# Attention front in two-batch pieces, input biases as rows, and one product slot per turn

## The edit

The front is cut into three pieces, batches 0 to 1, 2 to 3 and 4 to 7. Only the first two pieces' queries and keys are projected ahead of turn 0; self keys, self values and values of the first half move into turns 0 to 2. Four input biases are loaded as four rows of one tile, turned into columns by a PE transpose, and copied by DVE. The second half's and the weights' products take one slot a turn, at turns 3 to 5 and then 7, 9, 11, 13 and 15; the window biases' product moves to turn 16. On GpSimd the subtraction that makes `sshift` is left out, and DVE does it after its shift; ScalarE no longer makes any of the masked queries `Qv`. The normalisation of a batch starts and ends in one turn (turn 2b + 6), first on DVE's list, where its two PE transposes stood in two turns before. The first `tau` loads are issued earlier. The list `order` of the PSUM jobs follows.

```diff
         LAG_SCORES, LAG_VALUES = 3, 4
         batch_at = lambda t, lag: (t - lag) // 2 if (t - lag) % 2 == 0 and 0 <= t - lag < TICKS else None
         evac_batch = lambda t: batch_at(t, LAG_VALUES + 1)
-        pvtr_batch = lambda t: batch_at(t, LAG_VALUES + 2)
-        attnT_batch = lambda t: batch_at(t, LAG_VALUES + 3)
-
-        HAND = (TICKS, TICKS + LAG_VALUES + 1)
+        norm_batch = lambda t: batch_at(t, LAG_VALUES + 2)
+
+        HAND = (TICKS, TICKS + LAG_VALUES)
         WINDOW_AT = TICKS + 2
         window_batch = lambda t, lag: t - WINDOW_AT - lag if 0 <= t - WINDOW_AT - lag < NB else None
         TURNS = WINDOW_AT + NB + 2
@@ -228,32 +230,30 @@
         FRONT_AT = WINDOW_AT + HALF + 3
 
 
-        order = [("trS2_0", 6), ("bcols", 0), ("q_0", 1), ("trX_0", 7), ("k_0", 3), ("ks_0", 2), ("vs_0", 4),
-                 ("trS2_1", 6), ("trX_1", 7), ("ss_0", 4), ("vp_0", 5),
-                 ("q_1", 6), ("ks_1", 7), ("k_1", 3), ("bo", 4), ("wT", 5), ("vs_1", 6), ("vp_1", 7)]
+        PIECES = (range(0, 2), range(2, HALF), range(HALF, NB))
+        piece_of = lambda b: [b in batches for batches in PIECES].index(True)
+
+
+        order = [("rowsT", 0), ("trS2_0", 6), ("bcols", 0), ("trS2_1", 6), ("q_0", 1), ("trX_0", 7), ("k_0", 3),
+                 ("q_1", 5), ("trX_1", 7), ("k_1", 4)]
+        order += [("ks_0", 5), ("trS2_2", 6), ("vs_0", 3), ("trX_2", 7), ("ss_0", 5), ("vp_0", 4), ("q_2", 6),
+                  ("k_2", 7), ("ks_1", 7), ("vs_1", 7)]
         for t in range(TURNS):
-            if t == LAG_SCORES:
-                order += [("wF", 5)]
-            if t == LAG_SCORES + 1:
-                order += [("ss_1", 7)]
-            if t == LAG_SCORES + 2:
-                order += [("bw", 7)]
-            b = pvtr_batch(t)
+            b = norm_batch(t)
             if b is not None:
-                order += [(f"pvtr_{b}", 6 + b % 2)]
-            b = attnT_batch(t)
-            if b is not None:
-                order += [(f"attnT_{b}", 6 + b % 2)]
+                order += [(f"pvtr_{b}", 6 + b % 2), (f"attnT_{b}", 6 + b % 2)]
             b = batch_at(t, LAG_VALUES)
             if b is not None:
                 order += [(f"val_{b}", 6 + b % 2)]
+
+            order += {7: [("vp_1", 6)], 9: [("ss_1", 7)], 11: [("wT", 6)], 13: [("bo", 7)], 15: [("wF", 6)]}.get(t, [])
             if t == HAND[0]:
-                order += [("hq_0", 0), ("hk_0", 1), ("hv_0", 2)]
+                order += [("bw", 2), ("hq_0", 0), ("hk_0", 1), ("hv_0", 2)]
             if t == WINDOW_AT + 1:
                 order += [("wO", 6)]
             if t == HAND[1]:
                 order += [("hq_1", 6), ("hk_1", 7), ("hv_1", 6)]
-            order += {HAND[1] + 1: [("wC1", 7)], HAND[1] + 2: [("wC2", 6)], HAND[1] + 3: [("wR", 7)],
+            order += {HAND[1] + 2: [("wC1", 7)], HAND[1] + 3: [("wC2", 6)], HAND[1] + 4: [("wR", 7)],
...
             sp.dma_start(s2_tok[:, batches_of(0), :], by_seq("fside_BxSxS_0", 0)).then_inc(ld_s2[0], 16)
             sp.dma_start(x_tok[:, batches_of(0), :], by_seq("x", 0)).then_inc(ld_x[0], 16)
             sp.dma_start(wqkv[:, 1, :], A["L0_cond_Wk"]).then_inc(ld_wk, 16)
-            sp.dma_start(cols[:, BK2:BK2 + 1], col(A["L0_cond_bk"])).then_inc(ld_cols, 16)
             sp.dma_start(s2_tok[:, batches_of(1), :], by_seq("fside_BxSxS_0", 1)).then_inc(ld_s2[1], 16)
             sp.dma_start(x_tok[:, batches_of(1), :], by_seq("x", 1)).then_inc(ld_x[1], 16)
             sp.dma_start(wqkv[:, 2, :], A["L0_cond_Wv"]).then_inc(ld_wv, 16)
+            sp.dma_start(tau[:, 0:1], A["L0_cond2_tau_ctx"].partition_broadcast(128)).then_inc(ld_tau, 16)
+            sp.dma_start(tau[:, 1:], A["condB_tauraws"].partition_broadcast(128)).then_inc(ld_tau, 16)
 
             sp.dma_start(wo[:], A["L0_cond_Wo"].rearrange("(h d) c -> d h c", d=DH)).then_inc(ld_wb, 16)
             sp.dma_start(w_raw[:, 0, :], A["L0_attn_wq"]).then_inc(ld_wb, 16)
...
             sp.dma_start(cols[:, BO:BO + 1], col(A["L0_cond_bo"])).then_inc(ld_wb, 16)
             sp.dma_start(cols[:, BV:BV + 1], A["L0_cond_bv"].rearrange("(h d o) -> d h o", d=DH, o=1),
                          allow_slow_non_contiguous=True).then_inc(ld_wb, 16)
-            sp.dma_start(tau[:, 0:1], A["L0_cond2_tau_ctx"].partition_broadcast(128)).then_inc(ld_tau, 16)
-            sp.dma_start(tau[:, 1:], A["condB_tauraws"].partition_broadcast(128)).then_inc(ld_tau, 16)
             sp.dma_start(blend[:], A["cond_1024"].partition_broadcast(128)).then_inc(ld_blend, 16)
             sp.dma_start(b_raw[:], A["L0_ffn_b2"]).then_inc(ld_braw, 16)
             sp.dma_start(gamma1[:], A["L0_attn_gamma"].partition_broadcast(128)).then_inc(ld_g1, 16)
...
                 pool.wait_ge(valid_ready, 1)
                 pool.wait_ge(consts_ready, 1)
-                for b in range(half * HALF, half * HALF + HALF):
+                for b in PIECES[p]:
                     m = pool.tensor_scalar(sel[:, b, :], ident[:], valid[:, b:b + 1], None, ALU.mult)
                 m.then_inc(sel_diag, 1)
 
-            of_half = lambda buf, g, half: buf[:, g, half * HT:half * HT + HT]
-
-            def queries(half, gs):
-                job_wait_read(pool, f"q_{half}")
+            def queries(p, gs):
+                job_wait_read(pool, f"q_{p}")
                 pool.wait_ge(colmask_ready, 1)
                 for g in gs:
-                    m = pool.tensor_scalar(of_half(Qv, g, half), cut(qd, half), colmask[:, g:g + 1], None, ALU.mult)
+                    m = pool.tensor_scalar(piece(Qv[:, g, :], p), piece(qd, p), colmask[:, g:g + 1], None, ALU.mult)
                 m.then_inc(qv_pool, 1)
 
             def zero_values(half):
@@ -466,18 +464,16 @@
                 m.then_inc(vpad_ones, 1)
 
             select_tokens(1)
+            queries(0, range(G - 1, G))
             zero_values(0)
-            queries(0, range(G - 1, G))
+            queries(1, range(G - 1, G))
             pool.wait_ge(consts_ready, 1)
             pool.tensor_copy(identb[:], ident[:]).then_inc(consts_ready, 1)
             count_values(0)
+            select_tokens(2)
+            queries(2, range(G - 2, G))
             zero_values(1)
             count_values(1)
-            queries(1, range(G - 2, G))
-
-            def self_shift(b):
-                pool.wait_ge(negm_ready, 2 * b + 2)
-                pool.tensor_tensor(sshift[:, b, :], negm[:, b, :], nself[:, b, :], ALU.subtract).then_inc(sshift_ready, 1)
 
             def self_values(b):
...
                                        base=0, channel_multiplier=0).then_inc(rank_consts, 1)
 
             for b in range(NB):
-                self_shift(b)
                 self_values(b)
                 between(b)
 
             def window_queries(half):
                 job_wait_read(pool, f"hq_{half}")
...
             always = lambda ap: lambda b: ap
 
 
-            def transpose_self(half):
+            def bias_columns():
                 pe.wait_ge(consts_ready, 1)
-                pe.wait_ge(ld_s2[half], 16)
-                transposes(f"trS2_{half}", lambda i: s2_tok[:, half * HALF + i, :], HALF)
-
-            def transpose_keys(half):
-
-                pe.wait_ge(sel_ready, half + 1)
-                pe.wait_ge(ld_x[half], 16)
-                four_batches(f"trX_{half}", half, lambda b: x_tok[:, b, :], lambda b: sel[:, b, :], T)
+                pe.wait_ge(ld_rows, 16 * NROWS)
+                job_wait_free(pe, "rowsT")
+                job_full(pe.transpose(bank_of("rowsT")[:, 0:NROWS], bias_rows[:], ident[0:NROWS, 0:NROWS]), "rowsT")
+
+            def some_batches(name, batches, lhsT, rhs):
+                job_wait_free(pe, name)
+                for i, b in enumerate(batches):
+                    m = pe.matmul(bank_of(name)[:, i * T:(i + 1) * T], lhsT(b), rhs(b), start=True, stop=True)
+                job_full(m, name)
...
 
             def input_biases():
                 pe.wait_ge(ld_wq, 16)
                 pe.wait_ge(ld_wk, 16)
-                pe.wait_ge(ld_cols, 16 * 5)
+                job_wait_read(pe, "rowsT")
                 job_wait_free(pe, "bcols")
                 bank = bank_of("bcols")
                 pe.matmul(bank[:, EQ:EQ + 1], wqkv[:, 0, :], cols[:, BSELF:BSELF + 1], start=True, stop=True)
                 pe.matmul(bank[:, EK:EK + 1], wqkv[:, 1, :], cols[:, BPREV:BPREV + 1], start=True, stop=True)
                 job_full(pe.matmul(bank[:, ES:ES + 1], wqkv[:, 1, :], cols[:, BSELF:BSELF + 1], start=True, stop=True), "bcols")
 
-            def project_q(half):
-                job_wait_read(pe, f"trS2_{half}")
-                dense(f"q_{half}", wqkv[:, 0, :], cut(s2T, half), HT)
...
 
 
             def row_scores_free(t):
+                b = 2 * t // G
+                p = piece_of(b)
+                if 2 * t == PIECES[p][0] * G:
+                    pe.wait_ge(qv_vector, p + 1)
+                    pe.wait_ge(qv_pool, p + 1)
+                    job_wait_read(pe, f"k_{p}")
                 if t == 0:
```

(209 more changed lines are left out.)

61 lines of the change are left out of this document (36 added, 25 removed).

## The computation

```python
def cond(seq1, seq2, seq_len1, Wq, bq, Wk, bk, Wv, bv, Wo, bo, b_prev, b_self):
    B, L1, L2, DIN, DOUT, H = (8, 128, 128, 128, 128, 16)      # DH = 8, SCALE = 1/sqrt(8)
    query = seq2 + b_self
    key = concatenate([seq1 + b_prev, seq2 + b_self], 1)
    value = concatenate([seq1, seq2], 1)
    q, k, v = heads(query @ Wq + bq), heads(key @ Wk + bk), heads(value @ Wv + bv)
    score_prev = einsum('bhqd,bhkd->bhqk', q, k[:, :, :l1]) * SCALE
    score_self = (q * k[:, :, l1:]).sum(-1, keepdims=True) * SCALE
    score_prev = where(arange(l1) < seq_len1[:, None, None, None], score_prev, -inf)
    weights = softmax(concatenate([score_prev, score_self], -1), -1)
    attn = einsum('bhqk,bhkd->bhqd', weights[..., :-1], v[:, :, :l1]) + weights[..., -1:] * v[:, :, l1:]
    return merge_heads(attn) @ Wo + bo
# then, on (8, 128, 128): x = x + layer_norm(windowed sigmoid attention of 16 earlier tokens, wq/wkv/wo)
# and x = x + moe_ffn(cond2(x)): cond2 = EMA context, gates, 8 decaying traces, layer norm;
#      moe_ffn = top-1 of 8 experts, 128 -> 512 -> gelu -> 128, times the gate probability
```

## Where the time went without the edit

| what | value |
|---|---|
| median of 3 runs | 238.24 us |
| profiled execution | 238.66 us, span 236.9 us |
| PE busy | 180.4 us, 76% of the span |
| DVE, ScalarE, GpSimd busy | 117.8, 103.2, 92.9 us |
| chain that ended last | PE 63%, DVE 13%, POOL 7%, ACT 6%, DMA 4% |
| DVE row maximum (128x512 to 128x4) | 32 times, mean 686 ns |
| ScalarE exponential of the scores (128x512) | 32 times, mean 591 ns |

### Profiler output for the unedited kernel

The page is one execution under the profiler, slowest core; times in us unless marked ns, Lnnn a source line. Parts: engine busy times, 40 slices in busy tenths (PEclk is TensorE's granted clock), DMA queues, the critical chain, the costliest instruction groups (busy, mean ns, idle before and its releaser), DMA issues.

```text
span 236.9 us, 5260 instructions
## 1 busy us (share of the span) xinstructions
PE 180.4 (76%) x1987; PEld 142.8 (60%) x1987; DVE 117.8 (50%) x347; ACT 103.2 (44%) x235; POOL 92.9 (39%) x147
## 2 busy tenths in 40 slices
PE   1589985898988998999989099779721007999990
PEld 1449674776866764456576097669621006999980
DVE  2274562366777441265536990795486002455530
ACT  2123584335856667546456018203490001555540
POOL 3580544017575460042122810440572730244452
PEclk9999998559999999999999859979955555899997
DMA  5841006990000000000054000000000329000000
GB/s 135 216 115 25 0 0 195 232 270 1 7 4 3 0 3 3 0 0 3 4 170 186 0 0 1 3 0 0 0 4 0 112 81 320 11 29 22 27 7 2
DMA packets 14350, 12.97 MB, mean 55 GB/s; under 512 B 3477, under 2 KB 11744, under 8 KB 14326
## 3 DMA queue, kind: packets, MB, share of 16 engines
q1 hardware_dynamic: 12598, 10.98, 16.5%
q0 software_dynamic: 864, 1.59, 2.0%
q10 hardware_dynamic: 864, 0.07, 0.3%
HBM read 9.06 MB, written 4.03 MB: 55 GB/s over the span
## 4 chain that ended last, share of the span: by engine, by line
PE 63%; DVE 13%; POOL 7%; ACT 6%; DMA 4%; issue 4%; ACTq 1%; POOLq 0%; DVEq 0%
PE ps L1087 6%; PE ps L1100 6%; PE ps L722 6%; PE ps L931 5%; PE ps L639 5%; PE ps L887 5%; PE ps L645 5%; DVE t_Qv L1517 4%; PE ps L850 4%; PE ps L863 3%; POOL z_dram L618 3%; PE ps L853 3%; PE ps L771 2%; DVE t_mx L1384 2%; PE ps L634 2%
## 5 line engine op out<-in xcount | busy, mean ns | idle before, releaser
L1309 ACT ACTIVATE t_vw_pad<-ps,t_b_tile 128x128 f32<-128x128 f32 x60 | 17.1, 368 | 34.8 <-PE ps L1087 34.8
L1384 DVE TENSOR_REDUCE t_mx<-ps 128x4 f32<-128x512 f32 x32 | 20.6, 686 | 20.6 <-PE ps L722 20.6
L931 PE MATMUL ps<-t_ema,t_Qv 128*128 128x128 f32 x128 | 18.7, 312 | 8.5 <-DVE t_Qv L1517 8.5
L623 POOL DMA_INDIRECT out_dram<-t_vw_pad,t_P x15 | 15.1, 1007 | 25.7 <-DVE t_vw_pad L1679 25.1
L931 PEld LDWEIGHTS ps<-t_ema,t_Qv 128*128 128x128 f32 x128 | 18.1, 226 | 10.0 <-DVE t_Qv L1517 8.8
L1157 ACT ACTIVATE t_P<-ps 128x512 f32<-128x512 f32 x32 | 17.3, 591 | 15.0 <-PE ps L754 14.9
L722 PE MATMUL ps<-t_Ks,t_Qv 32*128 32x128 f32 x256 | 20.7, 303 | 3.3 <-ACT t_P L1157 2.5
L1170 ACT ACTIVATE t_P<-ps 128x512 f32<-128x512 f32 x32 | 16.5, 603 | 13.4 <-PE ps L853 13.4
L722 PEld LDWEIGHTS ps<-t_Ks,t_Qv 32*128 32x128 f32 x256 | 17.5, 205 | 7.4 <-DVE t_mx L1384 4.0
L729 PE MATMUL ps<-t_Qv,t_Ks 32*128 32x128 f32 x256 | 20.7, 304 | 0.0
L1517 DVE SCALAR_TENSOR_TENSOR t_Qv<-t_prodT,t_mod,t_blend 128x128 f32<-128x128 f32 x48 | 19.4, 474 | 0.2
(11 more groups left out here) (272 smaller groups left out, 402.5 us busy)
## 6 DMA issues: line engine op xcount, KB each, us to landing
t_Qw<-in_L_ffn_W_dram SPq DMA_DIRECT2D x1, 2048.0 KB, 8.8
z_dram<-t_empty_row SPq DMA_DIRECT2D x1, 1935.0 KB, 10.0
t_P<-z_dram SPq DMA_DIRECT2D x1, 1032.0 KB, 6.9
t_P<-z_dram SPq DMA_DIRECT2D x1, 645.0 KB, 4.5
t_rows<-in_fside_BxSxS_dram SPq DMA_DIRECT2D x2, 256.0 KB, 4.4
t_x_tok<-in_x_dram SPq DMA_DIRECT2D x2, 256.0 KB, 5.0
t_blend<-in_cond_dram SPq DMA_DIRECT2D x1, 512.0 KB, 3.9
t_P<-z_dram SPq DMA_DIRECT2D x1, 258.0 KB, 2.8
```

The lines of the kernel that those rows point to most:

```text
L623: pool.indirect_dma_start(out=out.rearrange("b s c -> (b s) c"), out_offset=bass.IndirectOffsetOnAxis(zs[:, i, TOKEN:TOKEN + 1].bitcast(U3 ...
L931: m = pe.matmul(ps[group][:, i * T:(i + 1) * T], Gb[:, b % NG, d, :], ema[:, 1 + d, :], start=(d == 0), stop=(d == ND - 1))
L1309: m = act.activation(hsT[:, n % 2, cs], ps[n % 2][:, cs], ACT.Gelu, bias=b1_tile[:, n % 2, c:c + 1])
L1384: dve.tensor_reduce(mx[:, b, G * j:G * j + G], MAX_BANKS[u % NM][:, :].rearrange("p (g t) -> p g t", g=G), AX.X, ALU.max).then_inc(max_rea ...
```

## Measured

Change in run time: -1.3%.

The changed kernel took 234.91 us (median of 4 executions, 234.68 to 239.17), the kernel before on the same chip 238.13 us (4 executions, 237.5 to 238.46). The ratio is 0.9865 with a 95% interval of 0.9836 to 0.9893; the execution of 239.17 us, with a lower granted clock, is left out of it. So 3.2 us were gained where 7.7 were forecast. The profiled execution took 234.68 us, with a span of 232.5 us against 236.9.

A forecast was written before the change was run, and what follows sets the result against it. PE was taken to bound the first attention, in turns stretched by waits and its clock. Terms 2.5 + 4 + 3 + 1.5 - 2.5 - 0.8 gave 7.7 us gained, so 230.5 us, range 226 to 236.

The forecast's parts named there:

- The front: Ahead of turn 0: two-batch pieces and rows that land sooner start turn 0 about 2.5 us earlier.
- The clock: First attention, granted clock 0.50 from 42 to 50 us: most of the drop vanishes as PE stays busy, gaining 4 us.
- The waits of turns 4 and 5: First attention: one product per turn and ScalarE freed of masked queries keep PE from going idle, gaining 3 us.
- sshift on DVE: First attention: ScalarE no longer waits behind GpSimd's 2.32 us on blend through the sshift queued after it, gaining 1.5 us.
- The joint normalisation: Ahead of the row maxima on DVE: PE waits some 0.5 us in each of five even turns, costing 2.5 us.
- The window biases' three products: Turn 16: the window biases move there, costing 0.8 us.
- All on the path, since everything later waits for the attention: Whole kernel: the summed 7.7 us gained in the first attention shortens the total in full.

## Afterwards

### Why the prediction was wrong

The prediction had the direction right and the size wrong (230.5 us, 226 to 236, for 234.91 us measured), and the direction came right by luck: all of the gain lies behind the attention, where none was forecast.

**The main cause: the attention did not end sooner. Its window's last scores start at 118.7 us for 118.0 before, where 7.7 us were to be gained. The waits of PE that were to vanish (3 us in turns 4 to 5, 1.5 us from sshift) were replaced by others, and the normalisation that now starts and ends inside one turn came on top.** From turn 3 to the window's last scores PE was idle for 7.7 us before and 9.9 us after. With a batch normalised over two turns again, and ScalarE's copy of attnT at the head of its turn, the changed kernel had 7.8 us of idle PE there, the same as before. So the 4.5 us of waits were not gained at all. The same run was 3.0 us shorter from turn 3 to the traces, which is what the joint normalisation costs here (2.1 us of idle PE, 0.9 us of busy PE).

The lead of 7.2 us at turn 7 did not last for another reason too: six products that had stood in turns 2 to 5 stand in turns 7 to 16 now, and take 1.1, 1.0, 0.6, 0.4, 0.8 and 0.6 us there, 4.5 us together. Work that is put off is a lead and no gain. Term by term, each from a single trace: 1.3 us ahead at turn 3; 3.9 us for the clock, as PE's busy time in turns 3 to 6 fell by 6.2 us (18.3 to 12.1) and 2.3 us of that are products moved out; 2.2 us more products behind turn 3 than before; 2.2 us more idle time; and 1.5 us more of PE's other work, 0.9 us of it by the normalisation. That leaves the attention about 0.7 us behind.

- **The front, forecast 2.5 us: right at turn 0, half of it at turn 3.** Turn 0 started at 16.37 us instead of 19.29, as the bias rows landed at 6.71 us (columns at 8.32) and the first pieces are half as long. At turn 3 only 1.3 us were left, because the self keys, self values and values had moved behind turn 0, turn 0's scores and the self keys took 2.0 us each and not 1.1, and the scores of turn 3 waited 1.1 us for ScalarE's masked values. In a second trace of the changed kernel both took 1.1 us, and turn 3 started at 27.1 us, 3.3 us ahead of before.
- **The clock, forecast 4 us: about right, by the estimate of 3.9 us above.** The granted clock stayed at 1.00 where it had been at 0.50 from 39 to 53 us. Not all of that reaches turn 9, though. In the trace of the kernel before with PE kept busy (the same program up to 130 us) the clock rose earlier and turn 7 started at 51.3 us, not 52.4; turn 9 started at 58.3 us as ever, since PE waited 2.1 us in turn 8 where it had waited 0.9.
- **The waits of turns 4 and 5, forecast 3 us: nothing gained. This is the step that failed, together with sshift's 1.5 us.** The prediction argued that one product a turn, with ScalarE freed of masked queries, keeps PE from going idle. From turn 3 to turn 7 PE was idle for 3.9 us, for 3.6 before. Gone are 2.7 us behind ScalarE's masked values and 1.0 us behind DVE. New are 2.1 us in turn 5 for the PSUM bank of the self keys, which DVE's product frees behind its row maxima, 0.9 us ahead of turn 4's scores and 0.8 us in turn 6; and in turn 8 PE waited 2.1 us for 0.9, 1.1 us of them for ScalarE's copy of the values' products. So turns 5 to 8 took 17.5 us at full clock, for 16.8 before with 11 us of them at half clock. With DVE's product ahead of the row maxima, turn 3 to turn 9 took 22.8 us for 24.4, with blend's maximum early too 21.7, in one execution each: these two orders were worth 2.7 us.
- **sshift on DVE, forecast a gain of 1.5 us: none seen, and the wrong way round in turn 7.** In the kernel before, the turn that ended behind GpSimd's 2.32 us on blend and ScalarE's wait for it took 3.4 us, only 1.1 us over an undisturbed one. The prediction saw that ScalarE waited for GpSimd's queue, and not that the operation would meet the same GpSimd instruction on DVE. It took 2.36 us beside the subtraction on blend, 0.17 us away from it. The Trainium skill, page "SBUF — State Buffer", section "SBUF: two separate sides", says that DVE with two SBUF inputs and a GpSimd operation that reads SBUF lock the shared port pair for a whole instruction; by that rule the trace agrees, with 2.36 us on both engines from the same start.
- **The joint normalisation, forecast 0.5 us in each of five even turns, 2.5 us: somewhat too small here.** Undoing it brought 3.0 us. An even turn took 3.2 us for 2.35 of an undisturbed one: after the scores come 0.38 us of transposes, about 1 us of four operations on DVE, and one row maximum of 0.61 us before PE may start again. And it goes on in turns 16, 18 and 20, which have no row maxima: there PE itself waits for attn ahead of the transpose at the turn's end (1.1 us at 93.9 to 95.0 us in turn 20, where the next window scores stand behind it). Not each 0.85 us is lost, as turns 12 and 14 of before took 3.4 and 3.2 us through other waits. Put alone into the kernel before, the same arrangement moved the window's last scores by 7.0 us and the time from 237.69 to 245.23 us; why it costs over twice as much there stays open. The window biases' three products, forecast 0.8 us, took 0.57 us.
- **"All on the path, since everything later waits for the attention": true, but it holds only if the stages behind keep their length, and they didn't.** Of the 4.4 us between the two profiled spans the attention holds -0.8. The trace stage took 28.0 us for 30.6, as the clock didn't fall behind PE's idle stretch at 155 us. The way from the last trace matmul to the ranking took 10.4 us for 12.3. The experts took 39.1 us for 40.1, as PE ran its first matmuls at 1.2 GHz for 4.7 us instead of 6.2. And 0.3 us were lost between. -0.8 + 2.6 + 1.9 + 1.0 - 0.3 = 4.4.

That these 4.4 us belong to the change isn't borne out. On another chip the changed kernel took 239.34 us (4 executions, 232.78 to 243.33) beside 239.03 us of before (7 executions, 231.99 to 240.96). With PE kept busy in the two idle stretches ahead of the trace matmuls, so that the clock stays at 1.00 there, the kernel before took 232.56 us and the changed one 234.16. A delay of about 0.7 us behind the window didn't lead the kernel before to the kept clock (239.89 us), though it doesn't settle what a shift of just that size does, as its trace was 2.0 us late at the traces. So the 3.2 us of the first comparison are most likely a matter of where the clock fell in those four executions of each kernel; each was traced once, so this is argued and not shown, and why their times agreed so well there stays open. So does the spread that is left in the changed kernel with PE kept busy, 229.85 to 237.19 us.

The rows behind the 1.9 us of the ranking are DVE's, before:

```profile
173.34 1.09 DVE L1628 TENSOR_TENSOR t_lg<-t_lg,t_br_bc 128x64 f32<-128x64 f32 x1
...
175.61 1.22 DVE L1632 TENSOR_TENSOR t_cand<-t_lg,t_lgm 128x64 f32<-128x64 f32 x1
```

and after:

```profile
171.15 0.22 DVE L1664 TENSOR_TENSOR t_lg<-t_lg,t_br_bc 128x64 f32<-128x64 f32 x1
...
172.50 0.21 DVE L1668 TENSOR_TENSOR t_cand<-t_lg,t_lgm 128x64 f32<-128x64 f32 x1
```

Operations on 64 values a lane take 0.22 us or 0.9 to 1.2 us, and the long ones lie in the stretch where GpSimd works on z in four operations of 1.18 us each (from 173.18 us before, 171.32 us after). The kernel before shows the short ones too, 0.22 and 0.21 us in the same two places, once PE is kept busy ahead of the traces: they follow from when the traces end and not from the change.

### What to carry to other kernels

A product moved to a later slot gives a lead and no gain: compare two kernels only at marks behind which both have the same work left. To say that waits will vanish, name for each the next thing that PE will wait for in its place. A result of one engine that another must pick up at the end of the same turn puts both in a row: leave a turn between, and count the cost in every turn that has it, also in those that drain the pipeline. When an operation is moved to an engine to escape a queue, look at what runs beside it at its new place; DVE beside GpSimd can cost more than the queue did. And follow the lead of one trace over the other stage by stage up to the end: a total that goes the right way can come from stages that the change doesn't touch, and a second chip or a kernel whose PE is kept busy helps to tell the two apart.

### What the runs showed of the hardware that was not expected

- One and the same kernel took 231.7 to 241.2 us in 19 executions on one chip, and 232.8 to 243.3 us for the changed one in 4 on another, while the first four of each lay within 1 us but for one. The places at which the granted clock rises and falls against the kernel's work differ from execution to execution. The Trainium skill, page "TensorE: Matmul & The Clock Gate", section "What's actually happening", says that the window over which activity is watched runs freely and does not start anew with a kernel; by that rule the traces agree: in the changed kernel turn 0's scores and the product behind them took 2.01 and 2.00 us in one execution, 1.09 and 1.06 us in another.
- The same PE idle stretch of 3 us at about 152 to 155 us, amid the traces' matmuls, was followed by a clock of 0.50 in the trace of before (for 3.4 us) and in that with the added delay (for 6.8 us), and by no fall in two traces of the changed kernel.
- 34 matmuls of no use, placed where PE waits for DVE, made the kernel before 6.5 us faster by medians (232.56 for 239.03 us). Its four times lie within 2.1 us, for 9.0 us in seven executions of before beside them, whose lowest was 231.99 us.
